# Making u with ScalarE's Silu straight from the convolution's bank, and making decays ahead of ScalarE's pieces from slot 9 on

### What does this kernel compute?

```python
h = layernorm(x) * (1 + ca) + sa                      # x: 2048 x 256, fp32
u, gate = split(h @ in_proj_w.T)                      # 512 channels each
u = silu(causal_depthwise_conv4(u) + conv_b)          # <- u, the part that changes
dt_r, B, C = split(u @ x_proj_w.T, [128, 144])        # 128, 16, 16
dt = softplus(dt_r @ dt_proj_w.T + dt_proj_b)
for t in time:                                        # 512 channels x 16 states
    state = exp(dt[t] * A) * state + (dt[t] * u[t]) * B[t]
    y[t] = sum_n(state * C[t])
x = x + ga * (((y + u * D) * silu(gate)) @ out_proj_w.T)
h = layernorm(x) * (1 + cb) + sb
# mixture of 64 experts, top 8 of them by weight, and a shared one, computed as 33 pairs
for each pair:  inter = silu(h @ w_gate) * (h @ w_up) * w_rep;  out += inter @ w_down
x = x + gb * out
```

### What does the change do?

In the pieces of chunks 1, 2 and 3, ScalarE writes u directly as Silu(2*v) from the bank, in the place of Tanh into tmp_b; VectorE's step (tanh + 1) * v is gone. AHEAD begins at 9 instead of 19, so in phases 1 and 2 the decay e = 0 of slots 10 to 19 is issued ahead of ScalarE's pieces too. The first chunk keeps Tanh and VectorE's step. The other activations stay: Exp for the decays, Tanh for the pairs' gates, Identity and Copy elsewhere.

```diff
-    AHEAD = range(19, 26)
+    AHEAD = range(9, 26)
     AHEAD_FIRST = range(9, 18)
...
                     ps = piece_bank(first + KH + b)
                     if k == tanh_slot:
                         sca.wait_ge(conv_ready, c * DB + b + 1)
-                        nc.scalar.activation(tmp_b[:, b, :], ps[:], ACT.Tanh).then_inc(u_th_ready, 1)
+                        nc.scalar.activation(u[:, b, :], ps[:], ACT.Silu, scale=2.0).then_inc(u_ready, 1)
...
             def pre_piece(c, k):
-                for b in range(DB):
-                    _, _, conv_slot, _, u_slot = conv_slots(c, b)
-                    ps = piece_bank(c * ROUND + KH + b)
-                    if k == u_slot:
-                        dve.wait_ge(u_th_ready, c * DB + b + 1)
-                        v.scalar_tensor_tensor(u[:, b, :], tmp_b[:, b, :], 1.0, ps[:], ALU.add, ALU.mult) \
-                            .then_inc(u_ready, 1)
                 for b in range(DB):
                     _, _, conv_slot, _, u_slot = conv_slots(c, b)
```

### Where does the old version spend its time?

How to read it: one execution, slowest core, us unless ns; L and a number is a source line. 1 busy time by engine, 2 the same in 40 slices (tenths; PEclk the granted TensorE clock), 3 DMA queues, 4 the chain that set the end, 5 groups by cost and what they waited for, 6 DMA issues and landing times.

```text
span 1017.1 us, 9560 instructions
## 1 busy us (share of the span) xinstructions
PE 948.6 (93%) x2414; PEld 430.5 (42%) x2414; DVE 827.7 (81%) x1167; ACT 383.7 (38%) x617; POOL 613.8 (60%) x542
## 2 busy tenths in 40 slices
PE   8878977889999999799999999899999999999997
PEld 4323323434334446344334446344444554444443
DVE  5799998999999888999999879999999653333343
ACT  2655555344444353444434353444444111111111
POOL 2388667679887893698888874699999600000000
PEclk7999999999999999999999999999999999999998
DMA  5122121354444453354435452355555423444441
GB/s 193 44 83 70 55 85 53 107 168 145 145 145 138 146 171 95 112 163 148 136 123 164 149 161 84 134 171 180 169 176 164 125 67 121 127 130 129 130 129 52
DMA packets 84363, 129.31 MB, mean 127 GB/s; under 512 B 11724, under 2 KB 32844, under 8 KB 84180
## 3 DMA queue, kind: packets, MB, share of 16 engines
q1 hardware_dynamic: 84000, 128.15, 40.8%
q10 hardware_dynamic: 308, 0.54, 0.2%
HBM read 125.75 MB, written 2.90 MB: 126 GB/s over the span
## 4 chain that ended last, share of the span: by engine, by line
PE 50%; DVE 5%; issue 2%; ACT 1%; DVEq 0%; ACTq 0%
PE bank L1369 15%; PE bank L1358 15%; PE bank L1347 14%; DVE states L974 2%; PE bank L1409 1%; DVE d_bu L959 1%; PE bank L1318 1%; PE bank L1242 1%; PE bank L1278 1%; DVE bank L932 1%; PE bank L1394 1%; PE bank L1342 1%; DVE bank L991 0%; DVE act L982 0%; PE bank L1428 0%
## 5 line engine op out<-in xcount | busy, mean ns | idle before, releaser
L495 POOL TENSOR_TENSOR prod<-states,c_repl 128x512 f32<-128x512 f32 x256 | 329.7, 1293 | 129.2 <-DVE states L974 110.9
L974 DVE TENSOR_TENSOR_SCAN states<-bank,carry,d_bu 128x512 f32<-128x512 f32 x248 | 313.5, 1276 | 6.1 <-ACT bank L632 3.3
L632 ACT ACTIVATE bank<-dt,a_neg 128x512 f32<-128x512 f32 x256 | 176.0, 690 | 251.4 <-DVE states L974 251.2
L504 POOL TENSOR_TENSOR y<-y,prod 128x512 f32<-128x512 f32 x192 | 246.2, 1283 | 21.8 <-issue 0.6
L1358 PE MATMUL bank<-h_moe,w_gu 128*128 128x512 f32 x512 | 244.0, 599 | 10.9 <-DVE bank L991 10.9
L1347 PE MATMUL bank<-h_moe,w_gu 128*128 128x512 f32 x512 | 243.7, 598 | 10.9 <-DVE inter L1001 10.8
L1369 PE MATMUL bank<-inter,w_down 128*128 128x512 f32 (+1 forms) x528 | 248.3, 593 | 1.4 <-DVE inter L1001 1.4
L648 ACT ACTIVATE act<-bank 128x512 f32<-128x512 f32 x132 | 78.5, 595 | 259.0 <-PE bank L1347 234.2
L1358 PEld LDWEIGHTS bank<-h_moe,w_gu 128*128 128x128 f32 x512 | 97.4, 191 | 135.9 <-issue 120.4
L1347 PEld LDWEIGHTS bank<-h_moe,w_gu 128*128 128x128 f32 x512 | 94.2, 190 | 138.9 <-issue 138.3
L1369 PEld LDWEIGHTS bank<-inter,w_down 128*128 128x128 f32 (+1 forms) x528 | 99.7, 190 | 123.7 <-issue 123.3
(11 more groups left out here) (145 smaller groups left out, 544.2 us busy)
## 6 DMA issues: line engine op xcount, KB each, us to landing
w_gu<-pair_w SPq DMA_DIRECT2D x132, 256.0 KB, 2.7
w_rep<-w_scratch SPq DMA_DIRECT2D x264, 128.0 KB, 3.1
w_down<-pair_w SPq DMA_DIRECT2D x132, 128.0 KB, 2.6
c_repl<-bc_scratch SPq DMA_DIRECT2D x64, 256.0 KB, 3.8
b_rep<-bc_scratch SPq DMA_DIRECT2D x63, 256.0 KB, 3.7
x_tok<-x_in SPq DMA_DIRECT2D x4, 512.0 KB, 3.9
out_dram<-x_mid SPq DMA_DIRECT2D x4, 512.0 KB, 2.8
w_in<-in_proj SPq DMA_DIRECT2D x1, 1024.0 KB, 7.2
```

Source lines behind the costliest of these rows:

```text
L495: nc.gpsimd.tensor_tensor(prod[:, r, e, :], states[:, hf, d, :], c_repl[:, hf, :], ALU.mult).then_inc(prod_done[hf], 1)
L504: nc.gpsimd.tensor_tensor(y[:, d, :], y[:, d, :], prod[:, r, e, :], ALU.add).then_inc(acc_done, 1)
L632: nc.scalar.activation(da_bank(p, i, c, e)[:], dt[p % 2][:, d, :], ACT.Exp, scale=a_neg[:, d, bass.ds(i * HALVES + c // 2, 1)]).then_inc(d ...
L974: v.tensor_tensor_scan(states[:, hf, d, :], da_bank(p, i, c, e)[:], d_input[:, e, :], carry[:, d, bass.ds(i * HALVES + hf, 1)], ALU.mult, ...
```

### What were the times without the change?

| | before |
|---|---|
| measured, median of 3 (lowest to highest) | 1019.05 us (1017.73 to 1020.2) |
| profiled execution, its own time | 1018.93 us |
| its span in the profile | 1017.1 us |
| TensorE matmul busy | 948.6 us (93%) |
| VectorE busy | 827.7 us (81%) |
| ScalarE busy | 383.7 us (38%) |
| GpSimd busy | 613.8 us (60%) |

### What happened to the run time?

The kernel now needs 0.61% more time.

The changed kernel takes 1025.18 us (median of 6, 1023.89 to 1026.39), the kernel before 1019.61 us in the same comparison (1017.25 to 1021.05). The ratio is 1.0061, 95% interval 1.0047 to 1.0076: 4.8 to 7.7 us slower. The profiled execution took 1026.14 us, its span is 1024.4 us. In the profile after, VectorE's and TensorE's lines are numbered 7 lower than before (scans L967, convolution L925); ScalarE's keep their numbers.

The account below looks back on a forecast made before the run. The prediction took VectorE, running without a gap where u is made, to set the pace of phases 1 and 2. Losses of 5.6 us there and 5.2 us in phase 0 summed to about 10 us slower: 1029 us, between 1020 and 1037.

Parts of the forecast that it names:

- Silu shares no table with Exp, two loads for each u: On ScalarE, each u costs a load before Silu and another before the next decay: 24 loads, 31 us.
- 1.28 us for one switch: On ScalarE, each table load around Silu was put at 1.28 us; only what passes ScalarE's gaps counts.
- the waits for the decay and the taps: Phases 1 and 2: second decay loses 0.4 us, next block's taps some 0.3 us; eight times 0.7 is 5.6 us slower.
- 0.6 us saved for each of twelve u: VectorE's removed step takes 0.6 us out of twelve places, 7.2 us in all, if nothing else moves.
- the prediction's way to the other side: Phases 1 and 2: loads fall into ScalarE's gaps, eight times 0.6 us comes off, about 1014 us; chance of faster 0.13.
- Phase 0, 5.2 us: Phase 0: with two loads the decay for the second scan ends 1.3 us later, four times, 5.2 us slower.
- TensorE may absorb part: Phase 0: TensorE, also busy there, may absorb part of the 5.2 us; no size given.

Follow-up runs that it names:

- run 7: Not a follow-up run: the words come from "gate, down, up and in_proj run 7 us without a gap", where run is a verb and 7 us a duration.

### Why was the prediction right in direction and range, and too high?

Main cause: the 24 table loads that Silu brings onto ScalarE. Added to the kernel before with nothing taken away, they made it 1.0101 times as long (1029.5 against 1018.12 us). Taken out of the change, by writing Tanh in the place of Silu, they turned 1.0061 into 0.997. Two ways, 10.3 and 9.3 us. The removed step on VectorE gives back part of it: with the loads there and the old order, 1.0101 fell to 1.0048 when VectorE's step went. The whole is the measured 1.0061, 1025.18 us; the forecast was 1029 us.

- **Silu shares no table with Exp, two loads for each u: right.** The profile after has 12 loads before Silu and 12 more before the decays, 1283 ns each, 30.8 us, and ScalarE's busy time rose by 31.0 us. Tanh after Silu needs none. The Trainium skill, "ScalarE: Activation LUTs", section "Table sets: the hidden batching unit", has Exp and Tanh in one set, and says that the loads go with the set and not with the function. By that rule, the trace agrees: Exp and Tanh alternate through the whole kernel before with no load between them.
- **1.28 us for one switch: near.** From the load's start to Silu's start are 1.30 us (253.20 to 254.50), and the overlap with the activation ahead is lost too: from the decay's start to Silu's are 2.01 us (252.49 to 254.50), and 0.63 us to Tanh's in the kernel with the new order and no added load. A switch costs 1.38 us. The Trainium skill, "ScalarE: Activation LUTs", section "What ACT_TABLE_LOAD costs", adds a drain of 1380 ns to the load and counts 2.66 us for each switch. The trace doesn't agree: the activation ahead, begun at 252.49 and 0.69 us long, ended 0.02 us before the load. The measurement decides, and about 1.4 us a switch is what this kernel pays.
- **In phases 1 and 2 the waits for the decay and the taps: right in kind, and the total near for a reason that is partly luck.** Forecast were 0.7 us for each of eight u, 5.6 us: a net loss of 0.4 at the second decay and some 0.3 at the next taps. After the change VectorE waits 0.26 us for the pair's Tanh, 0.72 us for the decay and 0.34 us for the taps, and 0.99 us more pass from one convolution to the next (14.40 against 13.41). But only the six steps between convolutions grew, and the last u of a phase cost nothing: 6 times 0.99 is 5.9 us. Too little for each and two too many nearly cancelled.
- **0.6 us saved for each of twelve u, because VectorE runs without a gap: the step of the argument that failed.** With VectorE's step gone and no load added, in the old order, the kernel took 1015.7 us, 2.9 us less and not 7.2, and the convolutions stayed 13.41 us apart. The reason is a second loop of the same length: VectorE's product releases TensorE, TensorE's gate, down, up and in_proj run 7 us without a gap, ScalarE scales, and the next convolution starts. Without the step VectorE merely waits 0.52 us there. In phase 0 the step was worth 0.01 us (34.41 and 34.40, from the first u_raw to dt_low). Beside the loads the step is worth more, 5.4 us by the two ratios above (1.0101 and 1.0048): there VectorE's line is the longer one, 14.43 us from one convolution to the next with the step and 14.07 without, and no gap opens before the convolution. So the error touches the forecast little, which took the 0.6 us off beside the loads. It touches more the prediction's way to the other side, in which the loads were to be hidden and 4.8 us gained.
- **Phase 0, 5.2 us, from a decay 1.3 us late for each of four u: the term that was mis-sized.** It measured 0.45 us. The second scan does wait, 1.16 us, as ScalarE and VectorE after show:

```profile
90.66 1.28 ACT L577 ACT_TABLE_LOAD   x1
91.95 0.60 ACT L577 ACTIVATE u<-bank 128x512 f32<-128x512 f32 x1
92.57 1.28 ACT L632 ACT_TABLE_LOAD   x1
93.86 1.30 ACT L632 ACTIVATE bank<-dt,a_neg 128x512 f32<-128x512 f32 x2
```
```profile
94.59 1.28 DVE L967 TENSOR_TENSOR_SCAN states<-bank,carry,d_bu 128x512 f32<-128x512 f32 x1 [1.16 <-ACT bank L632]
```

  Two things kept it from the end. The first load ran in the time in which, before, Tanh had sat idle for TensorE's bank (1.20 us for two of the four u, 0.91 for the others), and Silu started right behind it: one load of the two was hidden, nearly or wholly. And the wait, 1.16 us for two u and 0.90 for the others, takes the place of the step, 0.6 us, and for the former two also of VectorE's own wait for Tanh ahead of it, 0.53 us before. Nor does VectorE set that phase's pace: with the step gone and no load, the phase's stretch was 34.40 us against 34.41. TensorE is the one that has no room, before and after:

```profile
88.00:116.00 28.00, 28.00 (x66) 11.98 (x66) 25.96 (x25) 17.64 (x29) 20.70 (x20) 1.00 0.17 59
```
```profile
104.91 2.84 PE L1301 MATMUL bank<-u_raw,w_gu 128*128 128x512 f32 x6 [0.20 <-ACT bank L586]
```

  Before, it was busy for all of the 28 us from 88 to 116 us. After, it followed without a gap in the same part but for one, 0.20 us for a bank that ScalarE scaled behind the loads; that step of TensorE came 0.37 us late. The prediction said that TensorE may absorb part, and gave it no number.

Together: 5.6 and 5.2 us were forecast, about 10 in all. Measured are six steps of 0.99 us and 0.45 us of phase 0, 6.4 us, beside the 6.2 us of the ratio. The two profiled executions lie 7.3 us apart by their spans (1024.4 and 1017.1). The rest lies, to within 0.2 us, outside the steps that the change touches or goes with the clock: 1.2 us more ahead of the first u_raw, 1.6 us more for TensorE's lower clock in phase 1, 0.6 us less since in phase 2 it was the kernel before that had the lower clock, and 1.15 us less in phase 3, with a higher clock in one stretch.

The new order had no measurable worth. The kernel before with the order alone had 1.0006 (0.9996 to 1.0017); Silu with the old order had 1.0048, with the new one 1.0061, intervals that overlap. The new order moves the wait: in the old order VectorE's d_bu waits 0.85 us for ScalarE's copy of B, which stands behind the first load; in the new one that copy comes first, and Tanh, decay and taps wait.

Open: why the order alone, whose convolutions are 0.41 us further apart six times, is not 2.5 us slower in the times; and where the 2.9 us of the removed step come from beyond the 1.2 us that the traces show behind the last convolutions, the clock of phase 3 being one candidate.

### What carries over to other kernels?

Before an activation function is swapped for one that saves another engine a step, list the functions between which it will stand: if the next one needs another table, it costs two loads each time, here 1.3 us each (1.4 with the lost overlap) to save 0.6 us. An engine without gaps isn't alone on the path: follow what releases the first instruction of its cycle through the other engines, and if that loop is as long, taking work off the busy engine only opens a gap. Here the sign stood in the trace of the kernel before: the bank was ready 0.03 us before the convolution took it. Where a load can run while its activation would wait anyway, and where another engine sets the pace, it costs little; price each phase from its own rows.

### What did the runs show of the hardware that was not expected?

A table load doesn't wait for the semaphore of the activation it serves: in phase 0 the load started at 90.66, behind a decay, while TensorE's matmuls into the bank lasted until 91.80, and Silu followed at 91.95 with no idle time; before, Tanh sat 1.20 us idle for the same bank. From the load's start to the activation's a switch of tables took 1.30 us, the overlap lost with the activation ahead makes it 1.38, and no drain shows beside it.

TensorE's granted clock in two stretches of phase 3 differed between kernels whose program there is the same: 0.91 and 0.90 before and with the loads alone, 1.00 and 1.00 in the kernels with tanh(v) in u, one of each in the others. Phase 3 took from 227.77 to 230.68 us with it. In phase 1 of the change it fell behind an idle time of 2.14 us, and four matmuls took 3.59 us where they take 1.95; the same idle time in phase 2 brought no fall.
